# A gated linear attention and expert layer: VectorE's output product and residual, and TensorE's output projection, at other places of the step

## The diff under test

On VectorE, `gate_o` moves from before the third scan to behind `key_value` of the fourth pair, and `residual` from before the fourth scan to behind `log_norms`, right ahead of the statistics that read it. On TensorE, `project_o` moves from before `means` to behind `count`, and the third `reduce` moves behind `transpose_x`. No instruction is added or removed.

```diff
@@ VectorE's step
                 if within(s, SEQS):
                     key_value(s, b, 2)
-                if within(s - 1, SEQS):
-                    gate_o(s - 1, o)
                 if within(s, SEQS):
                     scan(s, b, 2)
...
                 if within(s, SEQS):
                     key_value(s, b, 3)
                 if within(s - 1, SEQS):
-                    residual(s - 1, o)
+                    gate_o(s - 1, o)
                 if within(s, SEQS):
                     scan(s, b, 3)
                 if within(s + 1, SEQS):
                     log_norms(s + 1)
                 if within(s - 1, SEQS):
+                    residual(s - 1, o)
                     second_stats(s - 1)
@@ TensorE's step
                 if within(s, SEQS):
                     reduce(s, b, 0)
                     expand_v(s, b, 3)
-                if within(s - 1, SEQS):
-                    project_o(s - 1, o)
                 if within(s + 1, SEQS):
                     means(s + 1)
...
                     count(s - 2)
-                if within(s, SEQS):
-                    reduce(s, b, 2)
+                if within(s - 1, SEQS):
+                    project_o(s - 1, o)
                 if within(s + 1, SEQS):
                     expand_v(s + 1, o, 1)
                 if within(s + 2, SEQS):
                     transpose_x(s + 2)
+                if within(s, SEQS):
+                    reduce(s, b, 2)
                 if within(s, SEQS):
                     reduce(s, b, 3)
```

## What the kernel has to compute

```python
x = x + attn(layernorm(x)); x = x + ffn(layernorm(x))
# attn: q, k, v = rmsnorm(x @ Wq), rmsnorm(x @ Wk), rmsnorm(x @ Wv); g = x @ Wg
#       gt = log_sigmoid(x @ Wgt) / 16
S = exp(gt_t) * S + k_t^T v_t          # per head, an 8 x 8 state
o_t = q_t @ S
return (silu(g) * rmsnorm(o)) @ Wo
# ffn:  top 2 of 8 experts; a token's place in an expert's buffer (320 rows) is a running count
buf[expert, place] += x
expert_out = square(relu(buf @ c_fc)) @ c_proj
out = sum over the two experts of probability * expert_out[expert, place]
```

## The kernel as it stood

| | before |
|---|---|
| time, median of 3 (lowest, highest) | 234.88 us (233.69, 236.58) |
| profiled execution: its own time | 234.44 us |
| profiled execution: span | 232.3 us |
| busy, whole span: PE, DVE, ACT, POOL | 184.7, 165.9, 119.9, 126.0 us |
| stretch 63.00 to 76.20 us (one step): PE, DVE, ACT, POOL busy | 11.55, 12.12, 10.01, 10.14 us |
| the same stretch: granted clock of TensorE | 1.00 |
| stretch 102.40 to 124.00 us (the last steps): granted clock | 0.86 |
| waits of yT for r_silu between 30 and 125 us | 5, together 4.8 us |

### Profiler output for the unedited kernel

The page is one execution under the profiler, slowest core; times in us unless marked ns, Lnnn a source line. Parts: engine busy times, 40 slices in busy tenths (PEclk is TensorE's granted clock), DMA queues, the critical chain, the costliest instruction groups (busy, mean ns, idle before and its releaser), DMA issues.

```text
span 232.3 us, 4168 instructions
## 1 busy us (share of the span) xinstructions
PE 184.7 (80%) x1127; PEld 159.4 (69%) x1127; DVE 165.9 (71%) x530; ACT 119.9 (52%) x313; POOL 126.0 (54%) x138
## 2 busy tenths in 40 slices
PE   7759999987979799885834968999999999997000
PEld 5448886866767687664523857989999999997000
DVE  4699998998989989897663105685675765754563
ACT  4669698877794959663345005633624625411000
POOL 8206472559697795959575600073565555666600
PEclk9988999999999999997995697999999999999955
DMA  3999990000010100000011143060642633201956
GB/s 103 282 253 192 226 364 6 0 17 24 11 34 11 34 11 23 25 14 23 11 46 46 37 118 111 3 177 28 180 139 63 186 94 106 86 23 44 335 200 217
DMA packets 26129, 22.68 MB, mean 98 GB/s; under 512 B 2464, under 2 KB 21552, under 8 KB 26112
## 3 DMA queue, kind: packets, MB, share of 16 engines
q1 hardware_dynamic: 23712, 17.99, 28.8%
q0 software_dynamic: 2400, 4.50, 5.7%
HBM read 11.39 MB, written 11.61 MB: 99 GB/s over the span
## 4 chain that ended last, share of the span: by engine, by line
PE 33%; issue 19%; DMA 16%; DVE 15%; POOL 6%; ACT 6%; SPq 2%; POOLq 1%; DVEq 0%; ACTq 0%
PE bank L1204 11%; PE wide L1192 9%; DMA xe<-slots 9%; DVE state L735 4%; PE wide L1071 3%; POOL slots L350 3%; PE bank L1179 2%; DMA xall<-L_attn_x 2%; DMA late_picked<-late 2%; DMA late<-y,late_token 2%; DMA slots<-rows,slot 1%; DVE wide L724 1%; POOL r_silu L333 1%; PE wide L1059 1%; SPq L229 1%
## 5 line engine op out<-in xcount | busy, mean ns | idle before, releaser
L378 POOL DMA_INDIRECT chosen<-y,tags x35 | 36.0, 1030 | 41.9 <-DVE y L948 36.1
L323 POOL TENSOR_TENSOR qs<-state,qT 128x512 f32<-128x512 f32 x32 | 40.9, 1279 | 26.3 <-DVE state L735 26.0
L1071 PE MATMUL wide<-qs,pick 128*128 128x256 f32 x128 | 35.6, 402 | 8.2 <-POOL qs L323 8.1
L350 POOL DMA_INDIRECT slots<-rows,slot x32 | 31.7, 990 | 15.7 <-issue 12.8
L735 DVE TENSOR_TENSOR_SCAN state<-decay,wide 128x512 f32<-128x512 f32 x32 | 38.7, 1209 | 0.8 <-ACT decay L455 0.7
L1204 PE MATMUL bank<-w,h 128*128 128x128 f32 x320 | 37.1, 275 | 1.7 <-issue 1.7
L1204 PEld LDWEIGHTS bank<-w,h 128*128 128x128 f32 x320 | 36.6, 192 | 1.9 <-issue 1.9
L1071 PEld LDWEIGHTS wide<-qs,pick 128*128 128x128 f32 x128 | 23.0, 194 | 17.1 <-POOL qs L323 9.9
L926 DVE TENSOR_TENSOR h<-h_relu 128x640 f32<-128x640 f32 x32 | 26.4, 825 | 5.4 <-ACT h_relu L618 5.0
L618 ACT ACTIVATE h_relu<-wide 128x640 f32<-128x640 f32 x32 | 22.2, 706 | 12.2 <-PE wide L1192 10.0
L948 DVE TENSOR_SCALAR y<-bank,tags 128x128 f32<-128x128 f32 x40 | 13.4, 347 | 19.2 <-PE bank L1204 19.2
(11 more groups left out here) (147 smaller groups left out, 376.5 us busy)
## 6 DMA issues: line engine op xcount, KB each, us to landing
slots<-empty_rows SPq DMA_DIRECT2D x8, 325.0 KB, 9.4
xe<-slots SPq DMA_DIRECT2D x8, 325.0 KB, 3.3
w<-L_ffn_c_fc SPq DMA_DIRECT2D x8, 256.0 KB, 3.6
w<-L_ffn_c_proj SPq DMA_DIRECT2D x8, 256.0 KB, 3.6
picked<-chosen SPq DMA_DIRECT2D x4, 512.0 KB, 5.4
chosen<-zero_rows SPq DMA_DIRECT2D x7, 256.0 KB, 7.7
late<-zero_rows SPq DMA_DIRECT2D x4, 256.0 KB, 7.9
late_picked<-late SPq DMA_DIRECT2D x4, 256.0 KB, 3.8
```

The source lines that it names most:

```text
L323: nc.gpsimd.tensor_tensor(qs[:, j % 2, :].rearrange("p (e t) -> p e t", e=2), state[:, j % 2, :].rearrange("p (e t) -> p e t", e=2), qT[:, ...
L350: nc.gpsimd.indirect_dma_start(out=slots, out_offset=bass.IndirectOffsetOnAxis(ap=slot[:, b, t, c:c + 1].bitcast(u32), axis=0), in_=rows[: ...
L378: nc.gpsimd.indirect_dma_start(out=chosen, out_offset=bass.IndirectOffsetOnAxis(ap=tags[:, b, j, 1:2].bitcast(u32), axis=0), in_=y[:, b, j ...
L1071: last = nc.tensor.matmul(OT[b][:, 0:T], pick[:, 2 * j + i, :, :], qs[:, j % 2, i * T:(i + 1) * T], start=(j == 0 and i == 0), stop=(j == ...
```

## Forecast, written ahead of the run

The prediction took a ring through VectorE, GpSimd and TensorE as the bound: about +1.0 us over four full steps, perhaps +0.2 in the last scanning step, expert stage untouched, giving 236.0 us, likely 233.6 to 238.6.

## Measured

New time over old: 1.0129, so slower.

| | before | after |
|---|---|---|
| time, median (lowest, highest) | 233.76 us (231.74, 236.58), 10 runs | 236.64 us (234.97, 237.82), 10 runs |
| ratio to before | | 1.0129, 95% interval 1.0091 to 1.0168 |
| profiled execution: its own time, span | 234.44, 232.3 us | 235.49, 233.3 us |

What follows compares the result with a forecast made beforehand.

Steps and rivals of the forecast that it cites:

- the four full steps: Consecutive loop steps from about 50 to 102 us, VectorE busy about 12.1 of 13.1 us; together predicted about +1.0 us.
- closing yT's wait: VectorE at product yT: its 0.92 us wait for GpSimd's r_silu leaves the path; scans three and four gain about 0.8 us.
- a ring through GpSimd and TensorE: Each step: GpSimd waits 1.47 us for VectorE's slot numbers, TensorE's first reduction 1.17 us for GpSimd's qs.
- The third scan right behind the first qs: VectorE: the third scan needs only the first qs, so it starts near 68.4 in place of 69.39.
- The projection at 72.36 on the old trace: TensorE: the queue from first reduction (68.46) through the counts ends at 72.36 without the projection, which then follows.
- VectorE idle about 0.5 us: VectorE, done with log_sum near 72.4, waits about 0.5 us because the residual hangs on the later projection.
- The ring longer by 0.2 to 0.3 us a step: Statistics start near 73.4 instead of 73.19 and slot numbers follow; four such steps give about +1.0 us.
- the tail of the sum: After the counts: projection 0.60 us to 72.96, then the residual 0.42 us, so statistics start near 73.4.
- the last scanning step: The scanning step counted beside the four full ones: perhaps +0.2 us.
- The slower rival: TensorE's longer idle lowers its clock every step; chain to the projection gains some 1.3 us; about 241 us; slower-by-over-2% chance 0.08.

## Review

### Why the prediction held in its direction, and where its sum was short

**The main cause.** The time rose from 233.76 to 236.64 us because the residual, the addition that the second norm's statistics read, waits for a projection that TensorE reaches late. With the projection alone moved up, from behind the slot counts to right behind the second reduction, and everything else of the change kept, the kernel took 232.98 us, 0.9982 of the kernel before (0.9940 to 1.0025). With it moved one expansion further back, the kernel ran at 1.0187 of the kernel before (1.0044 to 1.0329, from two runs), which by itself does not stand apart from the 1.0129 of the change. The traces put the three in order: in the third of the four full steps the residual waits not at all with the projection early, 0.55 us as changed and 1.09 us with the projection later, and the step takes 12.83, 13.46 and 14.01 us.

In the attention stage the traces add up as follows: the late projection costs 2.43 us in the four full steps (54.19 against 51.76), the rest of the change gains 1.15 us in them (51.76 against 52.91 before) and costs 0.99 us in the two stretches ahead, together the +2.26 us within 0.01. The third reduction, which the change moved too, kept its new place in the kernel that lost the slowdown, so that move alone is not the cause; what it is worth by itself was not measured.

**That closing yT's wait gains nothing by itself: right.** The prediction said that yT's 0.92 us for r_silu would leave the path and that the step, a ring through GpSimd and TensorE, would still get longer. The 4.8 us of waits for r_silu went to zero. With the projection early, the four full steps take 51.76 us against 52.91 before, so there the change as a whole pays; the move of yT was not run by itself. The Trainium skill, "Perfetto Trace Analysis", section Optimization Strategy, advises to find the gaps on the engine in question and to make the dependencies behind them start sooner or complete faster; the trace agrees only with a rider: here the gap of 0.92 us closed and one of 0.56 us opened on the same ring.

**The third scan right behind the first qs, near 68.4 on the old trace: right.** It was said to be held by the first qs alone. It waits 0.24 us for that qs and starts as the qs ends (70.80, scan at 70.83).

**The projection at 72.36 on the old trace, behind the counts, and VectorE idle about 0.5 us: right in mechanism.** The chain from the first reduction to the projection was put at 3.90 us and took 3.79; the wait was 0.55 to 0.57 us in three of the four full steps and 0.43 in the fourth.

**The ring longer by 0.2 to 0.3 us a step, four steps, +1.0 us: too small.** The four full steps grew by 0.34, 0.40, 0.33 and 0.21 us, together 1.28. The step that failed is the tail of the sum: from the projection's start to the residual's it allowed 0.60 us, and it took 0.86 (74.72 to 75.58); from there to the statistics it allowed 0.42 us, and it took 0.47.

**The steps around the loop's steady part: the first ones missed.** The sum began with the four full steps and put +0.2 us on the last scanning step. That step did grow by 0.26 us (13.28 to 13.54), with the residual waiting 0.92 us in it, but the one behind it gave 0.27 us back (8.17 to 7.90). The first two stretches, which the sum left out, gave +0.99 us. There the residual does not wait for the projection (with the projection moved up they stayed at 18.68 and 12.38 us). It had stood ahead of the fourth scan; now it is bare work behind log_norms, which in step 1 waits for ScalarE. VectorE's timeline of step 1, before:

```profile
34.15 0.42 DVE L709 TENSOR_TENSOR log_sum<-bank,log_k 128x256 f32<-128x256 f32 x1 [0.18 <-ACT bank L494]
34.50 0.29 DVE L761 BATCH_NORM_STATS2 ln_st<-x 128x6 f32<-128x128 f32 x1
```

and after:

```profile
35.48 0.42 DVE L709 TENSOR_TENSOR log_sum<-bank,log_k 128x256 f32<-128x256 f32 x1 [0.48 <-ACT bank L494]
35.83 0.41 DVE L754 TENSOR_TENSOR x<-wide,xall 128x256 f32<-128x256 f32 x1
36.28 0.29 DVE L761 BATCH_NORM_STATS2 ln_st<-x 128x6 f32<-128x128 f32 x1
```

From log_norms to the statistics it is now 0.80 us and was 0.35. Two pairs of dependent instructions, the third product with its scan and the residual with its statistics, now follow one another directly. With the residual alone moved, everything else as before, these two stretches grew by 0.72 us of the 0.99, and the kernel took 235.59 us, 1.0091 (1.0047 to 1.0136). That run's trace shows 1.08 us in the attention stage; by the runs it may be up to 3.2 us, and that difference was not settled.

**The slower rival, TensorE's clock falling in every step, to 241 us: did not come.** TensorE idled 1.16 us ahead of the first reduction, 1.17 before, and the granted clock from 50 to 102 us stayed at 1.00 (the full level, 2.4 GHz).

**The size.** Predicted was +1.1 us on the 234.88 us then known, the median of three runs; the ten runs put the kernel before at 233.76 us. So it is in part luck that the forecast time of 236.0 us came within 0.7 us of 236.64: the change itself, by the medians, was +2.9 us. The trace's +2.26 us is 0.99 of missed start and 1.28 in the full steps; the runs say 2.1 to 3.9 us.

### What to carry to other kernels

A wait on the busiest engine is worth closing only if the work put into it does not push something else of the same ring back: follow the moved instruction's consumer and producer once round, through every engine's queue, before counting the wait as won. In a chain across engines that each work off their own program, put the producer into the other engine's program where its input is ready, not merely where there is room: here that place, behind the second reduction and not behind the counts, was worth 2.43 us over four steps. And an instruction that stands between two dependent ones fills the time between them; moving it away had a price here also in the steps without a wait.

### What the runs showed of the hardware

**Dependent neighbours on VectorE.** A 128x256 tensor operation of 0.41 us lets an independent successor start 0.33 us after its own start (yT to scan, 71.34 to 71.67 with the projection early), but the statistics that read its result start 0.45 to 0.47 us after it; behind a 128x512 product an independent operation starts 0.59 us after the product's start (67.40 to 67.99 in the changed kernel), the scan that reads the product 0.71 us (72.88 to 73.59 with the residual alone moved). That is 0.12 to 0.14 us for each bare pair. The Trainium skill, "VectorE: DVE Perf Modes", section The DRAIN you can't avoid, says that the next operation waits for the pipe to empty and that a semaphore costs nothing extra, and adds that an operation which is not held starts earlier. The traces agree with the addition: a successor without a wait started 0.08 us before the end of the operation ahead of it. One that reads its result started only after that end, and whether the semaphore has a share in that no run here separates.

**TensorE's clock at the start.** The first scan started at 16.4 to 16.7 us in three of the six profiled executions and at 17.5 to 17.6 us in the other three, whatever the kernel. The stretches from 13 to 20 us (width, busy time and count of PE, weight loads, VectorE, ScalarE, GpSimd, granted clock, DMA share, GB/s) show what differs, here of the kernel before:

```profile
13.00:20.00 7.00, 5.93 (x25) 5.05 (x26) 6.35 (x16) 4.78 (x16) 1.28 (x1) 0.76 1.25 218
```

and of the kernel after:

```profile
13.00:20.00 7.00, 5.86 (x20) 4.91 (x21) 5.28 (x16) 3.71 (x11) 1.08 (x1) 0.51 1.27 217
```

TensorE had idled 2.57 us and 2.63 us before its first expansion. In the kernel before, its first eight products started 0.12 us apart, at the full level, and the clock fell after them; in the kernel after, they started 0.21 us apart, at about half (1.2 GHz). The six kernels run the same instructions up to the first scan. The kernel with the early projection, which has the rest of the change, shows 0.76, and the one with the residual alone 0.51. So these 1.1 us do not follow the change; as each kernel was traced once, what sets them stays open.
